# The first feed-forward block of a macaron transformer layer, fused with its projection and memory stage

### What does this kernel compute?

```python
x = L0_attn_x                                             # (4, 1024, 256), float32
x = x + 0.5 * ffn(layernorm(x), w_gate, w_up, w_down)     # silu(x Wg^T) * (x Wu^T), then Wd^T; hidden 1024
x = x + attn(layernorm(x), ...)
x = x + 0.5 * ffn(layernorm(x), w_gate, w_up, w_down)

# attn: 16 heads of 16, 4 memories
q, k, v = x @ w_q.T, x @ w_k.T, x @ w_v.T
sigma_q = elu(q) + 1
a_mem = einsum('bsd,mde->mbse', sigma_q, memories)
raw = einsum('bsd,md->mbs', sigma_q, memory_norms)
per_mem = a_mem / clip(raw, 1e-6)[..., None]
w = softmax(raw.mean(axis=-1), axis=0)                    # over the memories, one per batch row
mem_out = einsum('mbse,mb->bse', per_mem, w)
out = g * mem_out + (1 - g) * causal_attention(q, k, v)   # g = sigmoid(gate)
return out @ w_o.T
```

### What was edited?

The eight chunks of the first feed-forward block are written out one by one (they were a loop), and between the up products of chunk c TensorE now does the projection of chunk c-1 and four memory tiles of chunk c-3. The layer norm ahead of the projection has its own tiles and semaphores (`_p`, into `xTp`), the one of the feed-forward block keeps its own (`_f`). The up products keep the two double banks (`half(0)` to `half(3)`); everything else of the stage shares the four single banks. In the first block `silu` and the product with `up` now share one buffer, so that silu of step i waits for the low part of step i-2. All weights are split during chunk 0, and their loads come ahead of the rest of x. ScalarE meets Silu and Exp in each chunk. A tail holds the projection of chunk 7, the four last memory tiles of batch row 2 and the eight of batch row 3, with score products between them from earlier on. Head group 0 is loaded once the first block's last down product is done, head group 1 before the memory tiles of batch row 3 (it was after them), and the memsets of K's rows of ones go with those loads.

```diff
-            project_chunk(0, 0)
-            project_xT(1)
-            project_chunk(0, 1)
-            norms_of(0)
-            with pe.Fori(0, B - 1) as pb:
-                for cc in range(2):
-                    for t in range(CT - 1):
-                        memory_tile(pb, cc * CT + t)
-                    project_xT(pb * 2 + (2 + cc))
-                    memory_tile(pb, cc * CT + CT - 1)
-                    project_chunk(pb + 1, cc)
-                norms_of(pb + 1)
...
+            pe_xT(pe, ln_f, 0, bank)
+            for c in range(CHUNKS):
+                k = c - 1
+                pe.wait_ge(ln_f.xl_done, (c + 1) * DK)
+                mb, m0 = (c - 3) // 2, (c - 3) % 2 * CT
+                for j in range(FK):
+                    if c == 0:
+                        weights(j)
+                    pe_up(pe, ffn1, c, j)
+                    if j == 0 and c:
+                        pe.wait_ge(ffn1.x_done.sem, ffn1.x_done.after(c * CT - 1))
+                    if c >= 3:
+                        if j == 0:
+                            memory_tile(mb, m0)
+                        elif j == 1:
+                            pe.wait_ge(raw_step, ((k - 1) // 2) * RAW + (6 if k % 2 == 0 else 1))
+                            memory_tile(mb, m0 + 1)
+                        elif j == 2:
+                            added(mb, m0)
+                            memory_tile(mb, m0 + 2)
+                        elif j == 3:
+                            added(mb, m0 + 1)
+                    if k >= 0 and j == 3:
+                        if k and c < 3:
+                            pe.wait_ge(raw_step, ((k - 1) // 2) * RAW + (6 if k % 2 == 0 else 1))
+                        pe_xT(pe, ln_p, k, xT_bank(k))
+                        if c >= 3:
+                            added(mb, m0 + 2)
+                            memory_tile(mb, m0 + 3)
+                    if k >= 0 and j == 4:
+                        queries(k)
+                    if k >= 0 and j == 5:
+                        if c >= 3:
+                            added(mb, m0 + 3)
+                        keys(k)
+                    if k >= 0 and j == 6:
+                        values(k)
+                    if k >= 0 and j == 7:
+                        norms_T(k)
+                if c == 0:
+                    pe.wait_ge(wd_lo, 2)
+                    memories_wo()
+                    pe.wait_ge(sp_lo, 6)
+                if k >= 0:
+                    pe.wait_ge(v_free.sem, v_free.after(k * CT + CT - 1))
+                if c < LAST:
+                    pe_xT(pe, ln_f, c + 1, main_bank[2:4])
+                for t in range(CT):
...
+                    pe_down(pe, ffn1, c, t, down_bank(t))
...
+            def tail(start):
...
+                memory_tile(B - 2, CT)
+                memory_tile(B - 2, CT + 1)
+                added(B - 2, CT)
+                pe_xT(pe, ln_p, LAST, xT_bank(LAST))
+                added(B - 2, CT + 1)
+                memory_tile(B - 2, CT + 2)
+                queries(LAST)
+                added(B - 2, CT + 2)
+                memory_tile(B - 2, CT + 3)
+                start(START[:EARLY])
+                added(B - 2, CT + 3)
+                keys(LAST)
+                start(START[EARLY:2 * EARLY])
+                values(LAST)
+                norms_T(LAST)
+                start(START[2 * EARLY:3 * EARLY])
...
+                for t in range(BT):
...
+                    memory_tile(B - 1, t)
+                    start(START[(4 + t) * EARLY:(5 + t) * EARLY])
...
-            with sp.Fori(0, B - 1) as b:
-                for cc in range(2):
-                    project_chunk(b, cc)
+            for k in range(LAST):
+                project_chunk(k)
             for t in part_out + va_out:
-                sp.wait_ge(t.sem, t.after(2 * (B - 1) - 1))
+                sp.wait_ge(t.sem, t.after(2 * LAST - 1))
+            sp.wait_ge(ffn1.d_ready.sem, ffn1.d_ready.after(CHUNKS * CT - 1))
             load(0, 0)
...
+            sp.wait_ge(sl_done.sem, sl_done.after(DK * CHUNKS - 1))
+            sp.wait_ge(raw_turned.sem, raw_turned.after(CHUNKS - 1))
+            load(0, 1)
...
             sp.wait_ge(am_done.sem, am_done.after(2 * B * BT - 1))
-            load(0, 1)
             load(0, 2)
```

On ScalarE, for chunk c and step j (VectorE and GpSimd follow the same order with their own parts):

```diff
+                    act_silu(act, ffn1, c, j)
+                    if j:
+                        act_hi(act, ffn1, c, j - 1)
+                    if c == 0:
+                        weights(j)
+                    if k >= 0:
+                        if j == 3:
+                            act_xT(act, ln_p, k, xT_bank(k))
+                        elif j == 4:
+                            queries(k)
+                        elif j == 5:
+                            keys(k)
+                        elif j == 6:
+                            values(k, (0, 1))
+                        elif j == 7:
+                            values(k, (2, 3))
+                act_hi(act, ffn1, c, FK - 1)
```

More of the change, by code:

```diff
@@ L49 @@
 UW = F // UP
-RAW = 8
+RAW = 9
 Q_ROWS = (0, 0, 0, 1, 1, 2)
@@ L306, in build @@
+            sig = pair("sig", [P, DK, S], att)
+            xTp = pair("xTp", [P, DK, CW], att)
+            elu = sb("elu", [P, DK, CW], F32, att)
+            rest = sb("rest", [P, 2, CW], F32, att)
+            part = [sb(f"part_{n}", [P, 2, CW], BF16, att) for n in "hml"]
+            va = sb("va", [P, 2, HEADS, VW], F32, att)
             nrm = pair("nrm", [P, DK, MEM], att)
             nrm_raw = sb("nrm_raw", [P, DK, MEM], F32, att)
[L308 to L338, removed]
+            rawT_sb = sb("rawT_sb", [MEM, CW], F32, att)
@@ L339, in build @@
+            wmem = sb("wmem", [P, MEM], F32, att)
+            coef = sb("coef", [P, BT, MEM], F32, att)
+            silu = sb("silu", [P, 2, CW], F32, att)
+            gT = pair("gT", [P, FK, CW], att)
         with ExitStack() as r:
@@ L503, in products, with pe_up, pe_ffn_up, pe_down @@
             return last
-        def pe_ffn_up(pe, f, c, more, before=None):
-            for j in range(FK):
[L508 to L516, removed]
+        def pe_up(pe, f, c, j):
+            i = c * FK + j
+            for w, dst, ready, free in ((wgs, half(j % 2), f.g_ready, f.silu_done),
+                                        (wus, half(2 + j % 2), f.u_ready, f.mul_done)):
+                pe.wait_ge(free.sem, free.after(i - 2))
+                products(pe, dst, w, xT, lambda a, k: a[:, k, j * P:(j + 1) * P],
+                         lambda a, k: a[:, k, :], DK).then_inc(ready.sem, 1)
+        def pe_ffn_up(pe, f, c, more):
+            for j in range(FK):
+                pe_up(pe, f, c, j)
+                if more and j == 3:
                     pe_proj_T(pe, f, c + 1)
[L519 to L522, removed]
+        def pe_down(pe, f, c, t, dst):
             for j in range(FK):
@@ L529, in pe_ffn_down @@
             last.then_inc(f.d_ready.sem, 1)
+        def pe_ffn_down(pe, f, c, t):
+            pe.wait_ge(f.x_done.sem, f.x_done.after(f.down_at(c) + t - 2))
+            pe_down(pe, f, c, t, bank[2 + t % 2][:, 0:D])
         def proj_bank(c, t):
@@ L564, in pe_ffn, with act_silu @@
                 pe_proj(pe, f, c + 1)
             for t in range(CT):
-                if n_next is not None and t == (CT - 1 if f.second else 0):
-                    pe_xT(pe, n_next)
+                if n_next is not None and t == CT - 1:
+                    pe_xT(pe, ln_f, n_next, bank)
                 pe_ffn_down(pe, f, c, t)
[L570 to L574, removed]
-                    act.wait_ge(f.d_ready.sem, f.d_ready.after(c * 2 * CT + (CT - 1) if f.second else c * CT - 1))
-                act.activation(gT[0][:, j, :], gated[:, j % 2, :], ACT.Copy).then_inc(f.hi_done.sem, 1)
+        def act_silu(act, f, c, j):
+            i = c * FK + j
+            act.wait_ge(f.g_ready.sem, f.g_ready.after(i))
+            free = f.mul_done if f.second else f.lo_done
+            act.wait_ge(free.sem, free.after(i - 2))
+            act.activation(silu[:, j % 2, :], half(j % 2), ACT.Silu).then_inc(f.silu_done.sem, 1)
@@ L581, in act_ffn @@
-                act.wait_ge(f.mul_done.sem, f.mul_done.after(i - 2))
-                act.activation(silu[:, j % 2, :], half(j % 2), ACT.Silu).then_inc(f.silu_done.sem, 1)
+                act_silu(act, f, c, j)
                 if j:
-                    hi(j - 1)
-                if f.second and n_next is not None and j == 4:
+                    act_hi(act, f, c, j - 1)
+                if n_next is not None and j == 4:
                     act_proj(act, f, c + 1)
-                if between is not None:
-                    between(j)
@@ new lines, in dve_mul, with dve_ffn @@
+        def dve_mul(dve, f, c, j):
+            i = c * FK + j
+            dve.wait_ge(f.silu_done.sem, f.silu_done.after(i))
+            dve.wait_ge(f.u_ready.sem, f.u_ready.after(i))
+            dve.wait_ge(f.lo_done.sem, f.lo_done.after(i - 2))
```

(212 more changed lines are left out.)

686 lines of the change are left out of this document (316 added, 370 removed).

### What did one profiled run look like?

The page is one execution under the profiler, slowest core; times in us unless marked ns, Lnnn a source line. Parts: engine busy times, 40 slices in busy tenths (PEclk is TensorE's granted clock), DMA queues, the critical chain, the costliest instruction groups (busy, mean ns, idle before and its releaser), DMA issues.

```text
span 1368.6 us, 26011 instructions
## 1 busy us (share of the span) xinstructions
PE 1277.3 (93%) x8296; PEld 889.9 (65%) x8296; DVE 790.6 (58%) x1568; ACT 576.5 (42%) x916; POOL 397.1 (29%) x560
## 2 busy tenths in 40 slices
PE   6999999986988997699999989999998999999998
PEld 5888888885766774344434444444443888888987
DVE  5333333446767768588878877888882333433431
ACT  4222222433234230266656655666657333222222
POOL 3233333324224224122222222222222332322233
PEclk9999999998999998699999999999999999999999
DMA  8000000004223724844444443556100111100100
GB/s 277 1 0 0 0 0 0 1 5 149 78 81 106 167 92 67 119 62 81 71 72 72 71 85 67 87 80 89 27 9 25 39 31 31 31 26 20 31 16 16
DMA packets 90197, 78.10 MB, mean 57 GB/s; under 512 B 27904, under 2 KB 79104, under 8 KB 89856
## 3 DMA queue, kind: packets, MB, share of 16 engines
q1 hardware_dynamic: 90112, 76.98, 26.9%
HBM read 47.19 MB, written 29.36 MB: 56 GB/s over the span
## 4 chain that ended last, share of the span: by engine, by line
PE 85%; DVE 6%; issue 4%; ACT 2%; DMA 1%; SPq 1%; DVEq 0%; POOL 0%; POOLq 0%; ACTq 0%
PE big L501 33%; PE bank L527 13%; PE bank L1482 11%; PE bank L1450 9%; PE big L1467 9%; PE bank L501 5%; PE bank L1447 2%; PE bank L482 2%; ACT PT L1047 1%; DVE part_mx L1246 1%; DVE X L1208 1%; DVE xn L472 1%; PE bank L1495 1%; DMA Vg<-v_groups 1%; PE bank L543 0%
## 5 line engine op out<-in xcount | busy, mean ns | idle before, releaser
L1246 DVE TENSOR_REDUCE part_mx<-bank 128x1 f32<-128x512 f32 (+2 forms) x576 | 365.1, 685 | 94.9 <-PE bank L1450 93.8
L1047 ACT ACTIVATE PT<-big 128x1024 f32<-128x1024 f32 (+3 forms) x384 | 298.8, 810 | 247.0 <-PE big L1467 243.9
L661 POOL TENSOR_TENSOR gT_l<-gated,gT_h 128x512 fp32r<-128x512 f32 x128 | 167.3, 1307 | 361.7 <-ACT gT_h L576 361.1
L617 DVE TENSOR_TENSOR gated<-silu,big 128x512 f32<-128x512 f32 x128 | 88.0, 687 | 225.7 <-PE big L501 212.9
L1467 PE MATMUL big<-Q,K 99*128 99x512 bf16 (+3 forms) x768 | 189.8, 331 | 19.4 <-issue 15.5
L1450 PE MATMUL bank<-K,Q 96*128 96x128 bf16 (+2 forms) x1280 | 203.4, 269 | 4.1 <-DVE part_mx L1246 2.1
L895 POOL TENSOR_SCALAR_AFFINE_SELECT PT<-PT 128x256 f32<-128x256 f32 x256 | 103.6, 408 | 354.5 <-ACT PT L1047 351.6
L582 ACT ACTIVATE silu<-big 128x512 f32<-128x512 f32 x128 | 76.5, 598 | 288.0 <-PE big L501 288.0
L1450 PEld LDWEIGHTS bank<-K,Q 96*128 96x128 bf16 x1280 | 100.9, 99 | 141.5 <-DVE part_mx L1246 83.8
L1482 PE MATMUL bank<-PT,Vg 128*32 128x512 f32 (+3 forms) x1536 | 166.3, 505 | 1.5 <-ACT PT L1047 1.3
L527 PE MATMUL bank<-wd_h,gT_h 128*128 128x256 f32 x512 | 145.9, 285 | 0.4 <-POOL gT_l L661 0.4
(11 more groups left out here) (151 smaller groups left out, 1905.2 us busy)
## 6 DMA issues: line engine op xcount, KB each, us to landing
Q<-q_parts SPq DMA_DIRECT2D x192, 64.0 KB, 4.7
K<-k_parts SPq DMA_DIRECT2D x96, 128.0 KB, 5.2
v_groups<-va SPq DMA_DIRECT2D x32, 256.0 KB, 3.1
Vg<-v_groups SPq DMA_DIRECT2D x16, 512.0 KB, 7.3
X<-in_x SPq DMA_DIRECT2D x8, 512.0 KB, 9.5
o_groups<-Lg SPq DMA_DIRECT2D x16, 256.0 KB, 2.1
o_in<-o_groups SPq DMA_DIRECT2D x32, 128.0 KB, 2.4
out<-X SPq DMA_DIRECT2D x8, 512.0 KB, 2.9
```

What stands on the lines that cost most here:

```text
L617: dve.tensor_tensor(gated[:, j % 2, :], silu[:, j % 2, :], half(2 + j % 2), ALU.mult).then_inc(f.mul_done.sem, 1)
L661: pool.tensor_tensor(gT[1][:, j, :], gated[:, j % 2, :], gT[0][:, j, :].bitcast(F32), ALU.subtract).then_inc(f.lo_done.sem, 1)
L1047: act.activation(PT[:, h0:h0 + 2, 0:w], st[:, :, 0:w], ACT.Exp, scale=SCALE).then_inc(p_done.sem, 1)
L1246: dve.tensor_reduce(part_mx[:, g % 2, col:col + (nh - 1) * CT + 1:CT, slot], s, AX.X, ALU.max).then_inc(ring_free.sem, 1)
```

### How fast was the old version?

| | |
|---|---|
| median of 3 runs | 1370.44 us (1369.83 to 1371.55) |
| the profiled execution | 1370.57 us, its span 1368.6 us |
| TensorE matmul busy | 1277.3 us, 93% |
| VectorE busy | 790.6 us, 58% |
| ScalarE busy | 576.5 us, 42% |
| GpSimd busy | 397.1 us, 29% |

### What happened to the run time?

Slower: a run takes 5.1% more time than it did.

The changed kernel takes 1441.34 us (1440.54 to 1441.85, 4 runs) against 1370.99 us before, timed beside it: a ratio of 1.0514, with a 95% interval of 1.0495 to 1.0532. It is about 70 us slower.

The account below looks back on a forecast made before the run. The prediction took TensorE to bound the first feed-forward block, while the projection and memory stage lost time to waits and a lower clock. Gains of 50 + 15 less costs of 17 + 5, about 43 us, gave 1327 us, range 1303 to 1347.

Parts of the forecast that it names:

- a gain of 43 us: Whole kernel: 50 us of waits and clock plus 15 for earlier loads, less 17 and 5 of costs.
- The charge of 2 to 3 us a chunk for table loads and bank handovers: First block: TensorE loses this to alternating Silu and Exp table loads and bank handovers; 15 to 20 us in all.
- About 50 us of waits and clock: Projection and memory stage: hiding its TensorE waits behind up products regains about a quarter of roughly 220 us.
- some 195 ns a matmul: Projection and memory stage: the fair pace assumed for its wider matmuls, against 257 ns measured before the change.
- The tail: After the first block: last projection, four tiles of batch 2 and all of batch 3 stay exposed, bound by VectorE.
- Chunk 0, "about 5 us": First block's first chunk: it now carries all weight splitting, a cost of about 5 us.
- The earlier loads for the core, "about 15 us": Core's start: group 1's rows and two of four memsets come earlier, a gain of about 15 us.
- The way to a slower kernel: First block: ScalarE's and VectorE's in-order queues hold silu and product behind projections, seven chunks stall 10 us or more; about 1400 us.
- a chance of 0.04 for slower: Whole kernel: probability given to a slower result, beside 0.94 for faster and 0.02 for the same.

### Why was the prediction wrong?

The forecast was a gain of 43 us; the kernel lost 70. The main cause is a stall of TensorE of about 12 us in each of seven chunks of the first block, 83.7 us together in the trace of the changed kernel, which comes from GpSimd's program order and the halved staging buffers. GpSimd took the low parts of q and of k some 5 us after their inputs were there, the stores of these parts held back the stores of v, the two v buffers stayed taken, ScalarE could not empty the banks, and the next chunk's transposes waited. With GpSimd's order alone changed the kernel took 1356.9 us, 84.4 us less, and the seven waits were 13.5 us; with the buffers four deep again and the order left as it was it took 1387.4 us, 54 less, and the waits were 33.0 us.

- **The charge of 2 to 3 us a chunk for table loads and bank handovers, 17 us in the sum, is the step that failed.** It did not count the time at which a buffer comes free: the change takes the buffers of the parts and of v from four to two, and the price of that was never worked out. The stall was 12 us a chunk, and about 2 us where GpSimd's order fits. The table loads were as forecast, 1283 ns each; with Exp replaced by a copy, so that 14 of the 25 went, the kernel took 1432.1 us in one run, 9 us less.
- **The slower clock behind each stall was not in the sum.** TensorE idles 12 us, the granted clock drops from 1.00 to 0.50, which is its 1.2 GHz, and eight transposes and the first 48 down products then take 1.97 and 6.54 us. With GpSimd's order changed the wait ahead of them is 2.3 us, the clock stays at 1.00, and they take 1.08 and 5.66 us. That is 1.8 us in this chunk, and by estimate 12 in seven; with the 70.2 us by which the waits fell it accounts for some 82 of the 84.4 us. From the chain that ended last, in the changed kernel and with GpSimd's order changed:

```profile
242.21 6.54 PE bank L531 x48
```

```profile
206.26 5.66 PE bank L531 x48
```

- **"About 50 us of waits and clock" was too large, even without the stall.** It stood for about a quarter of the whole stage behind the first block, by a pace that was put at some 195 ns a matmul. With GpSimd's order changed, the stretch from the first down product to the last memory addition takes 475.9 us (53.6 to 529.5) against 491.5 before (39.5 to 531.0). Of these 15.6 us, 7.9 are work that only moved ahead of it (next point). That leaves 7.7 us, and 21 if the 13.5 us of waits are not held against it: an estimate of what hiding the stage brought. The tail was named among the costs, but no term of the sum stands for it.
- **Chunk 0, "about 5 us", was near.** The first down product starts at 54.4 us instead of 39.5, 14.9 us later. But 7.9 us of that are the products of the memories and wo, which the kernel before did from 279.4 to 287.3 us, inside the same block. So some 7 us are new; with them comes a wait of 6.45 us for VectorE's low parts in the middle of these products. Where the products start in the kernel before, and the wait in the changed one:

```profile
279.40 0.36 PE L501 MATMUL big<-wo_h,memTs_h 128*128 128x256 f32 x1
```

```profile
45.78 0.58 PE L507 MATMUL bank<-wo_h,memTs_h 128*128 128x256 f32 x1 [6.45 <-DVE mwo_l L1176]
```

- **The earlier loads for the core, "about 15 us", were right:** from the last memory addition to the first second-pass score product it took 33.5 us before and 19.7 after.
- **The way to a slower kernel was named nearly rightly:** in-order queues that stall each chunk by 10 us or more. But it put this on the queues of ScalarE and VectorE and on Silu. A queue did stall, by the order in which GpSimd and the stores were programmed. With a chance of 0.04 for slower, it was weighed far too lightly.

Put together as an estimate, 21 us for hiding and 14 for the earlier loads, less 84 for the stall, 12 for the clock behind it and 7 for chunk 0, make a loss of 68 us, near the 70 measured.

On the 50 us, the view of work by window (TensorE's busy time stands after the length of the window, its clock third from the end). Before, without 280 to 300 us, where the block's last down products and the moved products lie:

```profile
60.00:280.00 220.00, 219.22 (x1276) 193.57 (x1275) 83.16 (x180) 70.96 (x127) 80.14 (x69) 1.00 0.00 0
300.00:500.00 200.00, 172.24 (x820) 135.10 (x821) 136.81 (x293) 75.52 (x166) 66.00 (x62) 0.92 0.38 110
500.00:532.00 32.00, 30.68 (x159) 22.05 (x157) 28.50 (x59) 0.00 (x0) 0.49 (x1) 0.95 0.13 37
```

The changed kernel with GpSimd's order changed:

```profile
60.00:440.00 380.00, 366.81 (x2042) 312.41 (x2040) 193.73 (x431) 161.20 (x287) 136.10 (x123) 1.00 0.16 48
440.00:460.00 20.00, 15.52 (x109) 14.44 (x110) 9.42 (x17) 1.39 (x4) 7.27 (x6) 0.91 0.42 70
460.00:530.00 70.00, 58.23 (x290) 42.75 (x288) 52.53 (x105) 11.52 (x23) 11.24 (x9) 0.93 0.48 86
```

TensorE idles 0.8, 27.8 and 1.3 us in the first, 29.9 together, and 13.2, 4.5 and 11.8 us in the second, 29.4 together. So its idle time hardly shrank; what came back is the clock, 0.92 before over 200 us and below 1.00 over only 90 us now. More than half of the second sum is in the tail from 440 us on, where nothing is left to hide the last projection and the last memory tiles behind, and VectorE is busy 52.5 of 70 us.

### What carries over to other kernels?

When stages are merged, walk through the program order of every helper engine and ask at each step whether the input of the next instruction is there before that of the ones behind it: here an engine with 27% of its time busy set the pace, because it waited for the wrong thing first. When buffers are cut to make room, work out when each is free again, through the queue that empties it, and set that against the time of its next use. A wait that the profile puts down to one releaser can have a second one close behind, so mend the first cause that both hang on; reordering GpSimd gave 84 us, storing v earlier, which freed the releaser that the profile named, 35.

### What did the hardware show that was not expected?

The time that VectorE's normalisation takes, which reads and writes SBUF alone, depends on what GpSimd does at the time. The instructions that write `xn` for the next chunk of the first block, first in the changed kernel (shortest, median, longest in ns):

```profile
L478 DVE TENSOR_SCALAR xn<-X,mv_f,rstd_f x24: 399/1235/1290, 102.5 to 448.3; 128x256 f32<-128x256 f32 x24
```

and with GpSimd's order changed, 60 to 440 us:

```profile
L478 DVE TENSOR_SCALAR xn<-X,mv_f,rstd_f x24: 401/402/1307, 96.8 to 379.7; 128x256 f32<-128x256 f32 x24
```

Same instruction, three times the median: in the changed kernel it ran while GpSimd took low parts (231.83 to 235.75 us; the k low parts 232.93 to 235.28 in the chunk shown). Over the whole run of the changed kernel, `xn` is written 64 times with `mv_f`: the 19 instructions that had GpSimd at work for more than half of their time took 1235 to 1349 ns, the other 45 took 399 to 412. In the changed kernel these 3.9 us ended 4.5 us before the transposes began, so they did not set the wait there; with the stores of v moved ahead, and with four-deep buffers, the rows took 3.93 us and the transposes began 0.1 us behind them. The Trainium skill, "GPSIMD Engine Reference", section "1. Specifications", says that GpSimd shares SBUF interfaces with VectorE and contends with some of its instructions, those in a 2-port perf mode or with two SBUF inputs; these medians agree with that, though no run shows in which mode this instruction ran.

A switch of ScalarE's table shows the load and nothing more. In the changed kernel a copy ends at 217.71 us, the load starts at 217.72, takes 1.28 us, and Silu starts at 219.02. The Trainium skill, "ScalarE: Activation LUTs", section "What ACT_TABLE_LOAD costs", gives about 1283 ns for the load, which agrees, and about 1380 ns more for a drain, which does not show here.
